# Self-attention scores with the keys stationary and four heads' queries moving

**Profiler page.** The page is one execution under the profiler, slowest core; times in us unless marked ns, Lnnn a source line. Parts: engine busy times, 40 slices in busy tenths (PEclk is TensorE's granted clock), DMA queues, the critical chain, the costliest instruction groups (busy, mean ns, idle before and its releaser), DMA issues. The chain is left out here.

```text
span 1168.2 us, 27691 instructions
## 1 busy us (share of the span) xinstructions
PE 1062.8 (91%) x11208; PEld 864.8 (74%) x11209; DVE 628.4 (54%) x1147; ACT 314.9 (27%) x522; POOL 137.6 (12%) x172
## 2 busy tenths in 40 slices
PE   5888888769999999999999999874999999999993
PEld 5777777657887788788878888743787787778883
DVE  4666767654445344544354445577655664664641
ACT  4233233221112101211121111140443453444331
POOL 0000000000000000000000000011133333333331
PEclk9888999779999999999999999996999999999998
DMA  7000020000110011001100011191445644563432
GB/s 247 11 7 7 6 64 31 3 2 1 55 38 2 2 55 37 1 2 51 34 9 1 1 38 37 37 345 56 144 91 133 162 96 124 161 162 63 90 55 36
DMA packets 45138, 72.96 MB, mean 62 GB/s; under 512 B 6401, under 2 KB 14721, under 8 KB 45057
## 3 DMA queue, kind: packets, MB, share of 16 engines
q1 hardware_dynamic: 28544, 43.53, 11.2%
q0 software_dynamic: 7920, 18.76, 8.7%
q10 hardware_dynamic: 8592, 9.44, 2.6%
HBM read 53.56 MB, written 18.16 MB: 61 GB/s over the span
## 5 line engine op out<-in xcount | busy, mean ns | idle before, releaser
L642 PE MATMUL sa_proj<-xt_hi,sa_wq_hi 128*128 128x512 f32 x256 | 102.8, 401 | 0.0
L644 PE MATMUL sa_proj<-xt_hi,sa_wq_lo 128*128 128x512 f32 x256 | 101.2, 395 | 0.0
L643 PE MATMUL sa_proj<-xt_lo,sa_wq_hi 128*128 128x512 f32 x256 | 101.2, 395 | 0.0
L642 PE MATMUL sa_proj<-sa_wo_hi,sa_ot_hi 128*128 128x512 f32 x240 | 97.8, 408 | 0.0
L644 PE MATMUL sa_proj<-sa_wo_hi,sa_ot_lo 128*128 128x512 f32 x240 | 94.4, 393 | 0.0
L643 PE MATMUL sa_proj<-sa_wo_lo,sa_ot_hi 128*128 128x512 f32 x240 | 93.8, 391 | 0.0
L822 DVE TENSOR_TENSOR sa_qt<-sa_proj,consts 128x512 f32<-128x512 f32 x64 | 44.0, 688 | 92.2 <-PE sa_proj L644 92.2
L830 DVE TENSOR_TENSOR x<-sa_proj,x 128x512 f32<-128x512 f32 x64 | 43.6, 682 | 81.1 <-PE sa_proj L644 81.1
L1633 DVE TENSOR_TENSOR moe_at_lo<-moe_turn,moe_at_hi 128x512 fp32r<-128x512 f32 x35 | 24.1, 688 | 83.0 <-ACT moe_at_hi L1388 83.0
L637 POOL TENSOR_TENSOR rstd<-var,rsqrt_power 128x4 f32<-128x4 f32 x3 | 3.4, 1117 | 502.4 <-DVE var L870 502.4
L1175 POOL DMA_INDIRECT out_dram<-moe_y,moe_place_to x35 | 56.9, 1626 | 30.1 <-POOL moe_place_to L1172 30.1
(11 more groups left out here) (246 smaller groups left out, 2419.1 us busy)
## 6 DMA issues: line engine op xcount, KB each, us to landing
moe_gu_raw<-experts_dram SPq DMA_DIRECT2D x32, 512.0 KB, 3.9
moe_dn_raw<-experts_dram SPq DMA_DIRECT2D x16, 512.0 KB, 5.4
out_dram<-x SPq DMA_DIRECT2D x4, 1024.0 KB, 4.7
x<-x_dram SPq DMA_DIRECT2D x1, 3584.0 KB, 14.5
raw<-aq_dram ACTq DMA_DIRECT2D x3, 1024.0 KB, 5.4
raw<-ao_dram ACTq DMA_DIRECT2D x3, 1024.0 KB, 5.3
xn_dram<-x SPq DMA_DIRECT2D x3, 1024.0 KB, 12.5
raw<-xq_dram ACTq DMA_DIRECT2D x4, 256.0 KB, 5.9
```

The costliest lines, as they stand in the source:

```text
L642: pe.matmul(out, lhs_hi, rhs_hi, start=first, stop=False)
L643: pe.matmul(out, lhs_hi, rhs_lo, start=False, stop=False)
L644: return pe.matmul(out, lhs_lo, rhs_hi, start=False, stop=last)
```

**Old kernel.**

| quantity | before |
|---|---|
| median of 3 runs | 1171.48 us (1171.09 to 1175.41) |
| profiled execution | 1169.97 us, span 1168.2 us |
| mean granted TensorE clock | 0.953 |
| TensorE matmul (PE) busy | 1062.8 us, 91% |
| TensorE weight load (PEld) busy | 864.8 us, 74% |
| VectorE (DVE) busy | 628.4 us, 54% |
| ScalarE (ACT) busy | 314.9 us, 27% |

**Reference program.**

```python
q = (x @ Wq).reshape(b, n, H, HD).transpose(0, 2, 1, 3)      # H = 16, HD = 128, n = 32
k = (x @ Wk).reshape(b, m, HKV, HD).transpose(0, 2, 1, 3)    # HKV = 4
...
k = jnp.repeat(k, G, axis=1)                                 # G = 4
v = jnp.repeat(v, G, axis=1)
scores = jnp.einsum('bhnd,bhmd->bhnm', q, k) * scale
attn = jax.nn.softmax(scores, axis=-1)
out = jnp.einsum('bhnm,bhmd->bhnd', attn, v)
out = out.transpose(0, 2, 1, 3).reshape(b, n, H * HD)
return out @ Wo
```

**Patch.** The operands of the score matmul change places: the 32 keys of a sequence are stationary, and the 32 queries of all four heads move as one operand of 128 columns. There are 16 matmuls in a step instead of 64. The result has keys on the partitions and queries in the columns of each 32x32 block, so VectorE turns the blocks with a 32x32 transpose from PSUM into the probabilities' SBUF tile. Maximum and subtraction then read that tile, and the subtraction writes it in place. TensorE may write the next scores once the blocks have been turned, no longer once they have been shifted.

```diff
             def scores(i):
                 pe.wait_ge(proj_out, before(i) + 5)
-                at_least(pe, shifted, i)
+                at_least(pe, s_turned, i)
                 pe.sem_inc(pe_hold, 1)
                 for t in range(GT):
-                    for h in range(GQ):
-                        for j in range(BPT):
-                            cols = slice(t * P + j * SEQ, t * P + (j + 1) * SEQ)
-                            to = (t * GQ + h) * SEQ
-                            mm = pe.matmul(score[j * SEQ:(j + 1) * SEQ, to:to + SEQ], qt[:, h, cols], kt[:, cols],
-                                           start=True, stop=True)
+                    for j in range(BPT):
+                        cols = slice(t * P + j * SEQ, t * P + (j + 1) * SEQ)
+                        to = score[j * SEQ:(j + 1) * SEQ, t * GQ * SEQ:(t + 1) * GQ * SEQ]
+                        mm = pe.matmul(to.rearrange("k (h q) -> k h q", h=GQ), kt[:, cols], qt[:, :, cols],
+                                       start=True, stop=True)
                 mm.then_inc(s_full, 1)
...
-            scores = score[:, :].rearrange("p (n k) -> p n k", k=SEQ)
             per_row = prob[:, :].rearrange("p (n k) -> p n k", k=SEQ)
 
             def shift(i):
                 dve.wait_ge(s_full, i + 1)
-                dve.tensor_reduce(row_max[:, :], scores, AX_X, ALU.max).then_inc(s_max, 1)
+                dve.transpose(prob[:, :], score[:, :]).then_inc(s_turned, 1)
+                dve.wait_ge(s_turned, i + 1)
+                dve.tensor_reduce(row_max[:, :], per_row, AX_X, ALU.max).then_inc(s_max, 1)
                 dve.wait_ge(s_max, i + 1)
-                dve.tensor_tensor(per_row, scores, row_max[:, :, None].broadcast_to([P, NROW, SEQ]),
+                dve.tensor_tensor(per_row, per_row, row_max[:, :, None].broadcast_to([P, NROW, SEQ]),
                                   ALU.subtract).then_inc(shifted, 1)
```

More of the change, by code:

```diff
@@ L613, in self_attention @@
         qk_full, y_full, proj_out = sem("qk_full"), sem("y_full"), sem("proj_out")
-        s_full, s_max, shifted, exp_done = sem("s_full"), sem("s_max"), sem("shifted"), sem("exp_done")
+        s_full, s_turned, s_max, shifted, exp_done = sem("s_full"), sem("s_turned"), sem("s_max"), sem("shifted"), sem("exp_done")
         s_sum, s_inv, s_norm, probt_done = sem("s_sum"), sem("s_inv"), sem("s_norm"), sem("probt_done")
```

**Effect.** The edit hardly moved the run time (-0.49%).

| quantity | after | before, on the same chip |
|---|---|---|
| median of 6 runs | 1167.06 us (1166.22 to 1168.91) | 1172.12 us (1171.09 to 1176.85) |
| ratio | 0.9951, 95% interval 0.9930 to 0.9971 | |
| profiled execution | 1166.22 us, span 1164.4 us | 1169.97 us, span 1168.2 us |
| TensorE matmul busy | 1059.2 us | 1062.8 us |
| VectorE busy | 640.2 us | 628.4 us |

The kernel became faster by 5.1 us, 0.49% (the interval is 3.4 to 8.2 us), at the edge of the band that the prediction called most likely. The two profiled executions are 3.75 us apart.

What follows compares the result with a forecast made beforehand. TensorE was taken as the bound of the self-attention stage. Gaining 2 to 5 us on the scores less 0.7 us for one longer wait gave about 2.5 us, so 1169.0 us, range 1164.5 to 1173.0.

Steps and rivals of the forecast that it cites:

- the band that the prediction called most likely: Whole kernel: time within 0.5% of the kernel before, chance 0.73; faster by over 0.5% had 0.15.
- TensorE's time for the scores: Self-attention score matmuls: 1.23 us a step falls to likeliest 1.0 us, at most 1.10 us; 2 to 5 us over 16 steps.
- The size of the gain: Whole kernel: 2 to 5 us gained on the scores less 0.7 us for one wait, about 2.5 us.
- VectorE's extra turn: One more 32x32 transpose a step, 0.71 us, swallowed by VectorE's 1.54 us idle wait before the second residual.
- The one wait for the probabilities: TensorE's only wait for the probabilities in self-attention, 3.2 us, grows by about 0.7 us.
- The way to end slower: Score matmuls: column groups stop overlapping, 4.8 us a step, kernel about 1228 us; slower by over 0.5% had chance 0.12.
- the values' transposes: Four 128-column transposes in a row, 0.60 us, 0.15 us each; priced 32 score records in series at 4.8 us.

**Why the prediction was right on the way, and where a step was off.**

**TensorE's time for the scores is the result: right.** The prediction put the new stretch at 1.0 us a step against 1.23 us, a gain of 2 to 5 us over 16 steps. Measured were 1.01 us in every step and 20.85 - 16.17 = 4.68 us in the sum, of the 5.06 us by which the medians differ (ratio 0.9951, 0.9930 to 0.9971). The main cause is shown by undoing the merge alone: with keys stationary and the turn on VectorE kept, but one head to a matmul, the stretch was 1.23 us again and the kernel took 1172.68 us, 1.0001 of the kernel before. That also brought the instruction transfers back into TensorE's loop, but they are not the main cause: with one head to a matmul in one step of the loop and four in the others, 17 transfers fell in the loop, only the one-head stretches took 1.23 us, and the kernel took 1167.65 us.

**Why it gains: the width of the moving operand, up to a point.** All forms move 4,096 columns a step. With 32 columns a record the stretch took 1.23 us, 9.6 ns a record; with 64 columns 1.03 us, 16.1 ns; with 128 columns 1.01 us, 31.6 ns. From 64 to 128 columns the time follows the columns, about 0.25 ns each; at 32 columns a record costs 1.7 ns more than its columns do at that price (9.6 - 32 x 0.247), and that is the gain in an ordinary step. Whether the matmul or the weight load that comes with each carries the 1.7 ns was not separated. The Trainium skill, "TensorEngine Tiling (Array Packing)", section Instruction Overhead, puts an overhead of about 60 cycles on each matmul and says that one of 1 column takes as long as one of 60. That is said of the latency of one matmul. In these streams over four column groups a record of 32 columns takes 9.6 ns and one of 64 takes 16.1 ns, so 32 columns are not held to the price of 60 here, and the measurement decides.

**The size of the gain: too small, by two terms.** The forecast was 1169.0 us, about 2.5 us gained; 5.1 us were measured, with 1167.06 us inside the range of 1164.5 to 1173.0 us. Two things were missed. In three steps of the kernel before the score stretch took 1.55 to 1.65 us, 0.32 to 0.42 us more than in an ordinary step, with a break in its stream of matmuls; the single step from which the prediction read 1.23 us was one of the ordinary ones. These three make 1.10 us of the 4.68 us in this pair of traces; what they are worth on average is not shown, as with the turn put into the kernel before and its score matmuls left alone these steps took 1.23 to 1.36 us and the last one 1.72 us. And the prediction took off 0.7 us for the last step, below.

**VectorE's extra turn is swallowed: right in the ordinary steps.** The prediction said that VectorE's wait for TensorE before the second residual would take it up. That wait fell from 1.54 to 0.77 us, and the turn put into the kernel before by itself gave 1.0008 of its time (0.9997 to 1.0020).

**The one wait for the probabilities grows by 0.7 us: wrong.** TensorE's wait in the last step was 3.23 us before and 3.22 us after. The step that failed was to add the turn to the chain of the last step as if nothing stood between: the second residual does, and it waits for TensorE there as everywhere, 1.54 us before and 0.78 us after.

**The way to end slower: rightly left aside, wrongly priced.** Were the four column groups not to overlap, the prediction said, the kernel would take about 1228 us. They overlap with 128 columns too. Ordered so that four matmuls in a row use one group, the stretch took 2.39 us and the kernel 1192.61 us, against the 4.8 us taken from the values' transposes: a record of 128 columns costs 2.39 us / 32 = 75 ns there and not 150 ns. The 150 ns came from the modelled end of the four transposes (0.60 us). The matmul behind them, in the timeline of the kernel before, starts 0.36 us after the first of them (325.32 us):

```profile
325.68 0.48 PE L642 MATMUL sa_proj<-sa_wo_hi,sa_ot_hi 128*128 128x512 f32 x1
```

Read from start to start it is 90 ns each, and 32 such records make 2.9 us, much nearer to what was measured.

**What to carry to other kernels.**

Where small matmuls share the array by column groups, merge what shares the stationary operand until the moving operand is at least 64 columns wide here, and let neighbouring matmuls go to different groups; more width brought only 0.02 us a step more. Work added to another engine was free here because a wait for the bound engine stands behind it: read that wait from the timeline first (1.54 us for a turn of 0.72 us), at the end of the stage too. Read the stretch that a change acts on in every step and not in one, and time each form: two forms whose stretches differ by 0.02 us were 10 us apart, for the most part because of what happened at the jumps of a loop.

**What was not expected of the hardware.**

The change took the instruction transfers out of the loop: 69 in the kernel before and 41 after (1.13 and 0.67 MB), 21 against 1 between 400 and 650 us. That by itself was worth little: with one head to a matmul in one step of the loop 17 of them came back and the kernel still took 1167.65 us.

With two heads to a matmul TensorE stood 2.5 to 2.9 us at each of the two jumps of its loop, and behind each gap the granted clock was at the lower of its two levels, 1.2 GHz, for 3.4 us (0.50 of full speed from 407.4 to 410.8 us). Together these are an estimated 8.8 us in its profiled execution (1179.53 us), and so the larger part of the 10 us by which its median, 1177.03 us, is above the changed kernel's, though its score stretches are within 0.02 us. The same fall of the clock follows the 3.2 us wait of the last step, in the kernel before (740.1 to 743.5 us) and in the changed one (736.9 to 740.3 us): such a wait can cost more than its own length. It does not always: with four heads in two of the loop's four steps and two elsewhere, the clock fell behind the first gap of 2.85 us, and not behind the second of 2.84 us. The Trainium skill, "Runtime: NRT & Kernel Launch", section Instruction fetch mechanics, says that a taken branch to code outside the present window makes the engine wait for a transfer. A gap at the jump is what these runs show in two programs; that seven others, with or without transfers in the loop, have none (TensorE's weight loads wait at most 0.4 us for an instruction there) is measured as well. In each gap an instruction transfer starts, but one starts within 0.7 us of the jump in the kernels without a gap too where there are transfers in the loop, and what tells them apart stays open.
